# An adaptive LayerNorm and mixture-of-experts kernel: its prologue rebuilt, with three experts' weight loads placed between the batches' loads

## The edit

The batches' pipeline gets fewer stages: VectorE adds, sums, centres and normalises, ScalarE squares into PSUM, and GpSimd no longer works on the rows but issues their stores. The adapter comes in two smaller arrays, each with a semaphore of its own; small constants load from ScalarE's queue. An expert's load is cut in two DMAs, and experts 0, 1 and 2 are loaded behind the rows of batches 2, 4 and 6 on the sync engine's queue; experts 3 to 7 follow with no wait for stored rows. TensorE begins with 16 matmuls on constants. `gram` does one weight matrix of one expert a call, spread between the last batches and the routing, with three experts behind the table. One-hots are made for eight row tiles by an instruction. Gates go to a DRAM tensor of their own and come back by an indirect DMA for each tile. The up projection of tile 0 waits for two pieces of weights instead of four, its later pieces are waited for where they are used, and W1 is laid out by chunks. Rows are numbered by partition first.

```diff
+    xn_dram = nc.dram_tensor("xn_dram", [T, D], F32, kind="Internal").ap()
+    gates_dram = nc.dram_tensor("gates_dram", [T, E], F32, kind="Internal").ap()
+    xn_rows = xn_dram.rearrange("(p t) d -> p t d", p=P)
...
-            def store_rows(b):
-                sp.wait_ge(rows_low, b + 1)
-                sp.dma_start(xn_rows[b][:, :, 0:D], xs_words[:, b]).then_inc(xn_stored, 16)
+                for w in range(2):
+                    cols = slice(w * W1N, (w + 1) * W1N)
+                    sp.dma_start(raw[:, e, cols], w12[e, :, cols]).then_inc(raw_in[w][e], 16)
             sp.dma_start(lang_sb[:], lang).then_inc(lang_in, 16)
             for b in range(2):
                 load_rows(b)
-            sp.dma_start(norm_sb[:], norm_all).then_inc(bound_in, 16)
-            sp.dma_start(b1_sb[:], b1_t).then_inc(bound_in, 16)
             sp.wait_ge(lang_in, 16)
             for b in range(B):
+                load_adapter(b)
                 if b >= 2:
                     load_rows(b)
-                load_adapter(b)
-                if b == 2:
-                    sp.dma_start(wr_sb[:], w_router.rearrange("(k p) e -> p k e", p=P)).then_inc(router_in, 16)
-                    sp.dma_start(br_sb[:], b_router.broadcast_to([P, E])).then_inc(router_in, 16)
-            for e in range(4):
+                if b in (2, 4, 6):
+                    load_expert(b // 2 - 1)
+            for e in range(EARLY, E):
...
-            def norm_rows(b):
-                gamma, beta = (cnorm[:, b, j * D:(j + 1) * D].unsqueeze(1).broadcast_to([P, TPB, D]) for j in range(2))
-                pool.wait_ge(normalised, b + 1)
-                pool.tensor_tensor(x_sb[:, b], x_sb[:, b], gamma, ALU.mult).then_inc(scaled, 1)
-                pool.wait_ge(scaled, b + 1)
-                pool.tensor_tensor(x_sb[:, b], x_sb[:, b], beta, ALU.add).then_inc(xn_ready, 1)
-            for b in range(B):
-                norm_rows(b)
+            def store_rows(b):
+                pool.wait_ge(rows_low, b + 1)
+                pool.dma_start(xn_rows[:, b * TPB:(b + 1) * TPB], xs_words[:, b]).then_inc(xn_stored, 16)
+            for b in range(B - 1):
+                store_rows(b)
...
+            def gather_gates(t):
+                pool.indirect_dma_start(
+                    out=gate_of[:, t % RING], out_offset=None, in_=gates_dram,
+                    in_offset=bass.IndirectOffsetOnAxis(ap=gather_idx[:, t:t + 1], axis=0)).then_inc(gate_in[t % RING], 16)
...
+            def square(b):
+                act.wait_ge(mean_ready, b + 1)
+                after(act, std_ready, b - 1)
+                for s in range(TPB):
+                    last = act.activation(ps_junk[s], x_sb[:, b, s], ACT.Square, bias=neg_mean[:, b % 2, s:s + 1],
+                                          accum_out=squares[:, b % 2, s:s + 1])
+                last.then_inc(squares_ready, 1)
             def deviation(b):
-                act.wait_ge(var_ready, b + 1)
+                act.wait_ge(squares_ready, b + 1)
                 after(act, rstd_ready, b - 1)
-                act.activation(std[:, b % 2], mv[:, b % 2, :, 1], ACT.Sqrt, bias=eps[:]).then_inc(std_ready, 1)
-            def normalise(b):
-                act.wait_ge(shift_ready, b + 1)
-                for s in range(TPB):
-                    last = act.activation(x_sb[:, b, s], x_sb[:, b, s], ACT.Identity, bias=shift[:, b % 2, s:s + 1],
-                                          scale=rstd[:, b % 2, s:s + 1])
-                last.then_inc(normalised, 1)
+                act.activation(std[:, b % 2], squares[:, b % 2], ACT.Sqrt, bias=eps[:], scale=1.0 / D).then_inc(std_ready, 1)
...
+            for j in range(FIRST_STAGE, LAST_STAGE):
+                stages(j, (norm_rows_t, 1), (square, 0), (deviation, 0), (adapter_hidden, -1), (rows_t, -2), (rows_hi, 1))
...
+            regions[0] = number(act, RANK_LOW, 0), number(act, RANK_HIGH, 0)
+            rows_copy(0)
             act.wait_ge(scale_ready, 1)
-            for n in range(PIECES):
-                weights_high(n)
-            rows_copy(0)
+            weights_high(0)
+            weights_high(1)
             rows_copy(1)
-            weights_high(PIECES)
+            weights_high(2)
+            weights_high(3)
...
+            pe.wait_ge(ident_ready, 1)
+            for n in range(WARM_UP):
+                pe.matmul(bank[2][:, 0:2 * P], ident_bits[:, 0:P], ident_bits[:], start=True, stop=True)
             pe.wait_ge(consts, CONSTS)
-            for j in range(B + LAST):
-                if j == LAST:
-                    pe.wait_ge(router_in, 32)
-                stages(j, (rows_t, 0), (adapter_hidden, 1), (adapted, 2), (norm_rows_t, 5), (route, 6))
-                if j == 0:
+            for j in range(FIRST_STAGE, B - 1):
+                stages(j, (adapted, 0), (norm_rows_t, 1), (adapter_hidden, -1))
+                if j == -1:
                     pe.wait_ge(bounds_sq, 1)
                     pe.matmul(ps_sq[:, E], ones[:], sq_sum[:, E], start=True, stop=True).then_inc(bounds_mm, 1)
-                if j == B + 2:
-                    gram(0)
-            gram(1)
+                if j == 1:
+                    pe.wait_ge(router_in, 32)
+                stages(j, (route, 1), (rows_t, -2))
+            adapted(B - 1)
+            norm_rows_t(B - 2)
+            gram(0, 0)
+            route(B - 2)
+            gram(0, 1)
+            norm_rows_t(B - 1)
+            gram(1, 0)
+            route(B - 1)
+            gram(1, 1)
+            pe.wait_ge(xt_ready, B)
+            for e, w in ((2, 0), (2, 1), (3, 0)):
+                gram(e, w)
...
+            for e, w in ((3, 1), (4, 0), (4, 1)):
+                gram(e, w)
             for c in range(TOP):
                 for t in range(NT):
-                    pe.wait_ge(block_ready, c * NT + t + 1)
-                    mm = pe.matmul(ps_tab, at_lane[:, c, t], put[:, c, t], start=c == 0 and t == 0,
+                    pe.wait_ge(block_ready, c * 2 + t // TG + 1)
+                    mm = pe.matmul(ps_tab, at_lane[:, c, t // TG, :, t % TG], put[:, c, t // TG, :, t % TG], start=c == 0 and t == 0,
                                    stop=c == TOP - 1 and t == NT - 1)
-                if c == 0:
-                    pe.wait_ge(found_ready, 1)
-                    for n in range(4):
-                        lists = pe.matmul(ps_found[:, n], found_h[:, n:n + 1], ident_h[:, 0:COLS], start=True, stop=True)
-                    lists.then_inc(found_mm, 1)
             mm.then_inc(table_mm, 1)
-            gram(3)
+            pe.wait_ge(found_ready, 1)
+            for n in range(4):
+                mm = pe.matmul(ps_found[:, n], found_h[:, n:n + 1], ident_h[:, 0:COLS], start=True, stop=True)
+            mm.then_inc(found_mm, 1)
+            for e in (5, 6, 7):
+                for w in range(2):
+                    gram(e, w)
...
-            pe.wait_ge(w_low, PIECES)
             for t in range(2):
                 load_numbers(t, t)
-                up(weights_of(t), t, t)
+                up(weights_of(t), t, t, low_pieces=2 if t == 0 else None)
...
             def add_adapted(b):
                 dve.wait_ge(ad_mm, b + 1)
-                dve.tensor_tensor(x_sb[:, b], ps_ad[b % 2], x_sb[:, b], ALU.add).then_inc(sum_ready, 1)
+                for s in range(TPB):
+                    last = dve.scalar_tensor_tensor(x_sb[:, b, s], ps_ad[b % 2][:, s], 1.0, x_sb[:, b, s], ALU.mult, ALU.add,
+                                                    accum_out=sums[:, b % 2, s:s + 1])
+                last.then_inc(sum_ready, 1)
                 dve.wait_ge(sum_ready, b + 1)
-                after(dve, var_ready, b)
+                after(dve, squares_ready, b - 1)
+                dve.tensor_scalar(neg_mean[:, b % 2], sums[:, b % 2], -1.0 / D, None, ALU.mult).then_inc(mean_ready, 1)
+            def centre(b):
+                dve.wait_ge(mean_ready, b + 1)
+                dve.wait_ge(norm_in[b], 16)
                 for s in range(TPB):
-                    last = dve.bn_stats(stats[:, s], x_sb[:, b, s])
-                last.then_inc(stats_ready, 1)
-                dve.wait_ge(stats_ready, b + 1)
-                after(dve, shift_ready, b - 1)
-                for s in range(TPB):
-                    last = dve.bn_aggr(mv[:, b % 2, s], stats[:, s])
-                last.then_inc(var_ready, 1)
-            def norm_factors(b):
+                    last = dve.scalar_tensor_tensor(xs_words[:, b, s], x_sb[:, b, s], neg_mean[:, b % 2, s:s + 1], cnorm[:, b, 0:D],
+                                                    ALU.add, ALU.mult)
+                last.then_inc(centred_ready, 1)
+            def normalise(b):
                 dve.wait_ge(std_ready, b + 1)
-                after(dve, normalised, b - 1)
                 dve.reciprocal(rstd[:, b % 2], std[:, b % 2]).then_inc(rstd_ready, 1)
                 dve.wait_ge(rstd_ready, b + 1)
```

(158 more changed lines are left out.)

176 lines of the change are left out of this document (62 added, 114 removed).

## What the kernel has to compute

```python
# x: 8 batches x 256 rows x 256; per batch one of 10 "languages" picks the adapter and the norm
h = relu(x @ W1c[lang] + b1c[lang])                  # 256 -> 64
x1 = x + h @ W2c[lang] + b2c[lang]                   # 64 -> 256
n = layernorm(x1) * gamma[lang] + beta[lang]
logits = n @ W_router + b_router                     # 8 experts
top 2 of 8, softmax over the two -> gate per expert
for e in range(8):                                   # 256 -> 1024 -> 256
    y += gate[e] * (relu(n @ W1[e] + b1[e]) @ W2[e] + b2[e])   # rows routed to e
return x + y
```

## Where the time went without the edit

| what | value |
|---|---|
| time, median of 3 runs | 338.57 us (338.36 to 342.17) |
| the profiled execution: time, span | 340.11 us, 338.3 us |
| TensorE matmul busy | 288.3 us (85%) |
| VectorE busy | 220.5 us (65%) |
| ScalarE busy | 152.6 us (45%) |
| GpSimd busy | 129.5 us (38%) |
| moved by DMA | 38.80 MB |

### Its profile

The page is one execution under the profiler, slowest core; times in us unless marked ns, Lnnn a source line. Parts: engine busy times, 40 slices in busy tenths (PEclk is TensorE's granted clock), DMA queues, the critical chain, the costliest instruction groups (busy, mean ns, idle before and its releaser), DMA issues.

```text
span 338.3 us, 9932 instructions
## 1 busy us (share of the span) xinstructions
PE 288.3 (85%) x3469; PEld 255.8 (76%) x3470; DVE 220.5 (65%) x432; ACT 152.6 (45%) x253; POOL 129.5 (38%) x118
## 2 busy tenths in 40 slices
PE   3899898658148999999999999999999999999930
PEld 2457698527047979888989989888898999999920
DVE  2078937893657877868687777778687656565610
ACT  3159724000525464655656474556555444343410
POOL 3047850104000354544435353454445535353330
PEclk9999859955659999999999999999999999999995
DMA  5999999961700123232222323232322332333211
GB/s 161 262 342 430 426 403 409 412 218 50 279 0 2 34 50 50 43 53 35 51 43 49 47 47 47 37 47 43 50 45 47 63 50 49 50 47 47 33 16 16
DMA packets 18319, 38.80 MB, mean 115 GB/s; under 512 B 4706, under 2 KB 14818, under 8 KB 17090
## 3 DMA queue, kind: packets, MB, share of 16 engines
q1 hardware_dynamic: 8738, 27.99, 21.6%
q0 software_dynamic: 7488, 10.39, 19.6%
q10 hardware_dynamic: 2064, 0.07, 0.3%
HBM read 31.16 MB, written 9.50 MB: 120 GB/s over the span
## 4 chain that ended last, share of the span: by engine, by line
PE 56%; DVE 18%; issue 9%; ACT 5%; DVEq 3%; ACTq 3%; DMA 2%; SPq 1%; POOL 0%; POOLq 0%
PE bank L700 27%; PE bank L714 19%; PE bank L613 4%; DVE row_region L948 3%; ACT store L523 2%; DVE store L935 2%; ACTq L314 2%; DVE cond_region L880 2%; PE bank L685 2%; DVE cond_region L881 1%; DVEq L314 1%; PE bank L603 1%; DMA store<-in_x 1%; ACT xs_region L529 1%; DVE store L751 1%
## 5 line engine op out<-in xcount | busy, mean ns | idle before, releaser
L700 PE MATMUL bank<-xs_region,store 128*128 128x128 f16 x1872 | 112.4, 220 | 10.7 <-issue 5.6
L700 PEld LDWEIGHTS bank<-xs_region,store 128*128 x1872 | 106.7, 99 | 17.4 <-issue 16.6
L714 PE MATMUL bank<-store 128*128 x936 | 108.4, 273 | 0.0
L714 PEld LDWEIGHTS bank<-store 128*128 128x128 f16 x936 | 89.7, 98 | 10.2
L434 POOL DMA_INDIRECT xs_region<-xn_dram,gather_idx x39 | 38.5, 987 | 135.5 <-ACT row_region L543 120.9
L441 POOL DMA_INDIRECT out_rows<-row_region,scatter_idx x39 | 65.2, 1673 | 24.4 <-issue 10.4
L948 DVE SCALAR_TENSOR_TENSOR row_region<-bank,undo_up,b1s_sb 128x512 f32<-128x512 f32 x78 | 56.1, 748 | 22.3 <-PE bank L700 20.1
L536 ACT ACTIVATE store<-row_region 128x512 f16<-128x512 f32 x78 | 49.1, 630 | 34.6 <-DVE row_region L948 33.7
L935 DVE SCALAR_TENSOR_TENSOR store<-store,scale x32 | 41.1, 1284 | 35.5 <-ACT store L523 34.0
L955 DVE SCALAR_TENSOR_TENSOR store<-row_region,store 128x512 f16<-128x512 f32 x78 | 53.6, 699 | 2.2
L543 ACT ACTIVATE row_region<-row_region,xs_region 128x256 f32<-128x256 f32 x39 | 19.8, 508 | 77.8 <-DVE row_region L962 77.8
(11 more groups left out here) (130 smaller groups left out, 181.8 us busy)
## 6 DMA issues: line engine op xcount, KB each, us to landing
store<-in_w SPq DMA_DIRECT2D x8, 2048.0 KB, 17.4
store<-in_x SPq DMA_DIRECT2D x8, 256.0 KB, 4.5
cond_region<-in_c_norm SPq DMA_DIRECT2D x8, 256.0 KB, 4.8
xn_dram<-xs_region SPq DMA_DIRECT2D x8, 256.0 KB, 13.0
cond_region<-in_c_w SPq DMA_DIRECT2D x8, 192.5 KB, 3.7
cond_region<-in_b SPq DMA_DIRECT2D x1, 1024.0 KB, 18.0
xs_region<-xn_dram,gather_idx POOLq DMA_INDIRECT x39, 2.8
out_rows<-row_region,scatter_idx POOLq DMA_INDIRECT x39, 3.9
```

Of the source, the lines that this page charges most:

```text
L700: mm = pe.matmul(ps_h[slot][n][:, c], weights(pair[w], w, k * F + (n * FC // 2 + c) * P, P), xgt[:, slot, a, k], start=j == 0, stop=j == l ...
L714: mm = pe.matmul(ps_y[slot], ht[:, slot, a, c], weights(pair[w], w, W1N + c * D, D), start=c == 0 and a == HI and w == HIGH_AT, stop=c == ...
```

## Timing with the edit

New time over old: 0.9566, so faster.

The changed kernel took 325.66 us (median of 4 runs, 324.86 to 330.95) beside 340.37 us before (median of 4 runs, 338.36 to 342.23): a ratio of 0.9566, with a 95% interval of 0.9488 to 0.9645. That is about 15 us faster. Some executions of a program are slower than its others; the ratios here are of the fast ones alone, and the profiled execution of the changed kernel (330.95 us, span 329.2 us) is a slow one.

A forecast was written before the change was run, and what follows sets the result against it. TensorE, busy 77.49 of 80 us in mid-loop with its matmuls unchanged, bounds the loop, so gains lie in the prologue's chain of waits. 4 + 6 - 2.5 + 8 gave 15.5 us won: 323 us, range 315 to 331.

The forecast's parts named there:

- the batches' pipeline: Ahead of the loop: shorter pipeline, earlier first batch, single Gram calls bring last logits at about 50 instead of 54.72, 4 us won.
- the start of the main loop: Scales to first up projection: 11.7 us becomes about 3; first down projection then waits for pieces three and four; 8 us won.
- The wide one-hots: Routing ahead of the loop: twelve wide instructions taking 6 to 8 us replace 64 small ones of some 12; about 6 won.
- the Gram products behind the table: Between table and scales: three experts instead of one group cost 2 to 3 us more, counted as 2.5; scales at about 79.
- the prediction's strongest way to the other side: Prologue and loop: 2 MB loads delay batches 3 to 7, pipeline ends 10 us later, gathers hold scatters; about 342 us.
- its first term: Batches ahead of the loop: last logits at about 50 instead of 54.72, counted as 4 us won.

## Afterwards

### Why the prediction was right, and where it missed

The time was right: 323 us was forecast, in a range of 315 to 331, and 325.66 us was measured, 14.7 us less than before where 15.5 had been added up. One of its four terms, the batches' pipeline, was wrong all the same. **The main cause is the start of the main loop.** Before, the first up projection waited for four pieces of the first expert's weights; now its first half waits for one and its second half for the second, and the rest is waited for where it is used, with VectorE's factors and ScalarE's copy of the first rows moved to fit. From the scales to the first up projection the chain took 11.7 us before and 3.8 us after. In a kernel with all experts loaded behind the last batch, putting only this start back took the time from 325.1 to 334.3 us. In the changed kernel itself the same edit gave 333.25 us in one run and 341 to 346 us in three at a lower granted clock, too wide a spread for a price. The forecast had counted 8 us for it, and 7.9 us was found. It had also said that the first down projection would wait for pieces three and four; it follows the first up projection by 7.3 us, as it did by 7.0 before, so that wait cost nothing.

**The wide one-hots** are the second cause. Forecast were 6 us; with the 64 small instructions put back the kernel took 332.3 us, 5.3 us more by the ratios (2.4 either way). From the first one-hot to the Gram products behind the table it was 13.5 us with them and 6.2 us without, 7.3 us of the 8.6 by which that stretch shrank. This gain depends on where the weights are loaded: with all experts loaded last, the narrow ones took 326.0 us and the wide ones 325.1, a difference within the noise, since with the wide ones the last expert then lands at 76.7 us and the lists, there at 65.4, have time to spare.

**The batches' pipeline is the step that failed.** The prediction had the last logits at about 50 us instead of 54.7, so 4 us won, and said that the loads between the batches should not hold them, since DMA brings a batch sooner than VectorE finishes one. In the profile after they came at 58.6, and at 55.5 in an execution with only the one-hots altered behind them: in no profile are the 4 us won, and in these two 1 to 4 are lost. What was wrong is that DMA would bring a batch sooner than VectorE finishes one. It does with all experts loaded last, where the last batch's rows landed at 29.4 us, 8 us before TensorE took them up. With the loads between they were issued 4.5 us later, as the sync engine issued the loads first, and stood in the queue behind expert 2's 2 MB, the two experts before it having landed or all but landed: 14.5 us from issue to landing instead of 5.6. TensorE waited 3.15 us for them, and the granted clock was then 0.54 of full (from 40 to 50 us), near the lower level of 1.2 GHz, so that four adapter matmuls took 1.9 us instead of 1.1. With all experts loaded last the logits did come at 49.4, so the estimate for the rebuilt pipeline was sound, and the loads spoiled it. That was the mechanism of the prediction's strongest way to the other side, in which the loads delay five batches by 5 us each and the pipeline ends 10 us later. The rows of those batches did take 7.6 to 14.5 us instead of 4.0 to 5.6, but in the profiles the pipeline ended only 1 to 4 us later; the delayed scatters that went with it did not come, since the loop kept its length.

Yet moving the loads behind the last batch gains nothing that can be measured (325.1 against 325.7 and 327.7 us in two samples): the last expert then lands at 76.7 us instead of 70.6, and the Gram products behind the table wait for it. **Two chains meet at the scales**, rows to routing to table, and weights to Gram products, and the loads between the batches shorten the second by about as much as they add to the first (6 us, against 6 to 9 us in the logits). The prediction counted only the first.

**The Gram products behind the table** were put at 2.5 us of loss. From the start of the last Gram stretch to the scales it is 9.6 us against 7.7, so 1.9 us. Behind the logits 1.3 us was lost that the prediction did not have: the last rows' low part and its store now stand ahead of the gates on VectorE and GpSimd.

By the profile that gives 3.9 + 1.3 - 8.6 + 1.9 - 7.9 + 0.3 = -9.1 us for the execution of 330.95 us. With the logits at 55.5 instead of 58.6 it is 12, and the medians show 15. The last 3 us are not shown by a profile, as both profiled executions of the changed kernel took over 330 us. They must lie ahead of the loop, which took 239.1 to 240.9 us in all eight profiles: an estimate from that and from the spans of 323.1 to 324.5 us puts the first up projection near 84 us in the other runs, against 88.3 in the profile and 97.7 before. So that the sum of 15.5 came out within 1 us of the measured 14.7 is in part luck: its first term is found in no profile of a kernel with the loads between, and what made up for it is accounted for only in part, by the one-hots' stretch. The rest of the change (the split Gram calls, the gates through DRAM, the first matmuls on constants, the numbering of the rows) was never put back alone, so what each part of it gives or costs is not shown. What lets TensorE's clock stay at half through the batches in some executions and not in others is not settled either: in one execution with only the loop's start put back it was 0.51 of full from 22 to 50 us and the logits came at 68.6, with nothing altered ahead of them; with the loads last it was 1.00 there, and seven of eight runs with the new start lay between 325.0 and 326.2 us, while one took 334.3.

### What to carry to other kernels

Where a loop's first step waits for all of a prepared buffer, wait for the part it reads; the whole gain shows if the later parts are ready before they are used. Where two chains meet, price both before giving one of them the queue: a big load put between small urgent ones on the same queue delays those behind it by its issue and by its bytes, and the delay counts where it exceeds what the small ones had to spare (here 13.4 us late with 8 to spare). And a step on one chain is worth its full size only while that chain ends last; here the same one-hots were worth 5.3 us, or nothing that could be measured, as the loads stood.

### What the runs showed of the hardware

The rows of the last batch (256 KB) on the sync engine's queue took 14.47 us with expert 2's 2 MB issued just ahead of them, 13.95 and 13.68 us in two other profiles, and 5.6 us without; DMA ran at 402 GB/s from 22 to 50 us in the profile after, with the DMA share at 1.03. The landings kept the order of issue: expert 2's halves at 37.3 and 40.6 us, the rows at 42.8, expert 3's first half at 45.7. This agrees with the Trainium skill, page "DMA: Bandwidth & Descriptors", section "Queues, rings and completion order", by which each DMA engine takes the descriptors of one ring in their order.

The wide one-hots ran faster than their size would suggest: VectorE's instructions of the kernel after, by line (duration ns min/median/max, first and last start, forms):

```profile
L929 DVE TENSOR_TENSOR cond_region<-iota_tile,cond_region x4: 318/320/326, 68.7 to 71.9; 128x320 f16<-128x320 f16 x4
L930 DVE TENSOR_TENSOR cond_region<-iota_lane,cond_region x4: 684/686/689, 68.9 to 72.2; 128x1024 f16<-128x1024 f16 x4
```

1024 elements a partition in float16 took 686 ns, as long as the 681 ns of 512 elements in float32 in the adapter's sum of before, which reads one operand from PSUM:

```profile
L751 DVE TENSOR_TENSOR store<-bank,store 128x512 f32<-128x512 f32 x8 | 5.4, 681 | 9.4 <-PE bank L586 9.4
```

The Trainium skill, page "VectorE: DVE Perf Modes", section "What auto-detection actually checks", has a two-source operation take two elements a cycle where every tensor is 16-bit with unit step; the trace agrees, with the row tiles put innermost so that the repeated operand too has unit step over eight elements. The price is on TensorE, which then reads both operands with a step of eight elements. One table matmul took 262 ns (median), and 261 to 262 ns in three other profiles with wide one-hots, against 214 ns in the old layout, and 213 to 214 ns in the two profiles with it put back; TensorE still waited for VectorE there (9.2 us in all in the profile after).
